# Attentional factorization machine: another head, and another place for transposes and grams

**Trace summary.** One profiled execution on the slowest core, in us unless ns is written; L12 is line 12 of the kernel. 1 busy time (PEld: TensorE's weight loads), 2 busy tenths in 40 slices (PEclk: granted clock), 3 DMA queues, 4 the chain that ended last, 5 costly groups with the idle time before them and its releaser, 6 DMA issues.

```text
span 824.0 us, 26357 instructions
## 1 busy us (share of the span) xinstructions
PE 767.5 (93%) x10550; PEld 277.6 (34%) x10550; DVE 720.3 (87%) x1226; ACT 629.6 (76%) x674; POOL 551.4 (67%) x537
## 2 busy tenths in 40 slices
PE   0358988999999999999999999999999999999998
PEld 0123323333333333333333333333333333333332
DVE  3357978899999999999999999999999999999994
ACT  0246767888988878888888788888887888888785
POOL 5367777767766676667666766776667667766720
PEclk9969999999999999999999999999999999999999
DMA  7933231111111111111111111111111111111000
GB/s 244 251 42 25 23 23 28 28 25 24 24 22 23 19 25 22 23 24 23 23 23 19 24 23 22 24 23 22 23 20 24 22 22 26 22 22 23 12 1 1
DMA packets 20029, 27.57 MB, mean 33 GB/s; under 512 B 10026, under 2 KB 10148, under 8 KB 20004
## 3 DMA queue, kind: packets, MB, share of 16 engines
q0 software_dynamic: 16896, 17.07, 15.8%
q1 hardware_dynamic: 2165, 9.94, 3.1%
q10 hardware_dynamic: 942, 0.22, 0.1%
HBM read 20.59 MB, written 6.61 MB: 33 GB/s over the span
## 4 chain that ended last, share of the span: by engine, by line
PE 84%; DMA 8%; POOL 5%; issue 2%; ACT 1%; DVE 0%; ACTq 0%; POOLq 0%
PE Z L627 50%; PE SG L644 25%; POOL rows L328 5%; PE SG L658 4%; DMA rows<-in_L_rec_emb_v_dram,idx 4%; DMA rows<-table,joint_idx 4%; PE Z L589 4%; ACT H L562 0%; DMA idx_raw<-in_r_x_dram 0%; PE Z L722 0%; ACT pV L507 0%; PE Z L701 0%; ACT y_sb L573 0%; ACTq L261 0%; ACT w_all L514 0%
## 5 line engine op out<-in xcount | busy, mean ns | idle before, releaser
L481 DVE TENSOR_TENSOR X<-V 128x992 f32<-128x992 f32 (+15 forms) x1024 | 635.3, 692 | 31.9 <-ACT V L536 20.9
L328 POOL DMA_INDIRECT rows<-table,joint_idx x496 | 515.5, 1039 | 211.3 <-issue 140.4
L562 ACT ACTIVATE H<-Z,bias 128x992 f32<-128x992 f32 x512 | 515.7, 1093 | 107.7 <-PE Z L627 105.0
L627 PE MATMUL Z<-X,w_sb 64*64 64x496 f32 x4096 | 465.3, 589 | 5.8 <-DVE X L481 3.3
L627 PEld LDWEIGHTS Z<-X,w_sb 64*64 64x64 f32 x4096 | 145.7, 132 | 278.0 <-issue 274.3
L644 PE MATMUL SG<-H,score_w 128*32 128x496 f32 x2048 | 232.6, 583 | 0.0
L644 PEld LDWEIGHTS SG<-H,score_w 128*32 128x32 f32 x2048 | 56.8, 109 | 166.0 <-issue 92.6
L507 ACT ACTIVATE pV<-V,pmask 128x1024 f32<-128x1024 f32 x64 | 84.3, 1320 | 0.1
L451 DVE TENSOR_TENSOR prod<-SG,gram 128x496 f32<-128x496 f32 x32 | 21.6, 674 | 51.2 <-PE SG L644 51.2
L496 ACT COPY V<-Z 128x1024 f32<-128x1024 f32 x31 | 31.4, 1013 | 40.3 <-PE Z L589 40.3
L658 PEld LDWEIGHTS SG<-V,pV 128*32 128x32 f32 x4096 | 44.6, 109 | 24.8 <-issue 20.2
(11 more groups left out here) (50 smaller groups left out, 47.6 us busy)
## 6 DMA issues: line engine op xcount, KB each, us to landing
rows<-table,joint_idx POOLq DMA_INDIRECT x496, 3.6
table<-joined SPq DMA_DIRECT2D x8, 792.0 KB
H<-in_L_rec_emb_v_dram SPq DMA_DIRECT2D x4, 768.0 KB, 9.0
rows<-in_L_rec_emb_v_dram,idx POOLq DMA_INDIRECT x16, 7.8
w_all<-in_L_rec_w_dram,idx POOLq DMA_INDIRECT x16
idx_raw<-in_r_x_dram SPq DMA_DIRECT2D x2, 64.0 KB, 1.9
idx_raw<-in_r_x_dram ACTq DMA_DIRECT2D x2, 64.0 KB, 2.2
table<-tail SPq DMA_DIRECT2D x2, 54.7 KB
```

What stands on the lines that cost most here:

```text
L328: pool.indirect_dma_start(out=rows[t % 2][:, g * FILL_M + m, half, c0:c1], out_offset=None, in_=source, in_offset=bass.IndirectOffsetOnAxi ...
L481: last_one = nc.vector.tensor_tensor(xo, vj, vi, ALU.mult)
L562: nc.scalar.activation(H[:, s % H_SLOTS, :, COLS * g:COLS * g + COLS], Z[:, z_slot(t, r), :, 0:COLS], ACT.Relu, bias=bias[:, 0:1]).then_in ...
L627: done = nc.tensor.matmul(Z[64 * par:64 * par + 64, z_slot(t, r), half, 0:COLS], w_sb[k, :], X[k, s % X_SLOTS, par, GROUP * g:GROUP * g + ...
```

**Old kernel.**

| what | value |
|---|---|
| median of 3 runs | 824.18 us (821.02 to 827.26) |
| profiled execution: time, span | 825.99 us, 824.0 us |
| busy over the span | TensorE 767.5, VectorE 720.3, ScalarE 629.6, GpSimd 551.4 us |
| TensorE busy in 0-20, 20-40, 40-60, 60-80 us | 0.00, 7.71, 9.55, 17.41 us |
| TensorE busy in 80-100, 100-120, 120-140, 140-160 us | 19.52, 16.98, 17.81, 19.06 us |
| TensorE busy in 205-400 and 400-600 us | 194.41 and 199.43 us |
| VectorE, ScalarE busy in 400-600 us | 187.50, 166.05 us |
| granted TensorE clock, mean of the span | 0.99 |

**Task.**

```python
V = emb_v[x]                                   # 32 x 2048 x 64
iu, ju = np.triu_indices(32, k=1)
VV = V[iu] * V[ju]                             # 496 pairs
hid = relu(einsum('pbk,kh->pbh', VV, at_w) + at_b)
score = einsum('pbh,ho->pbo', hid, at_h)
pooled = sum(VV * score, axis=0)
logit = pooled @ p + w0 + sum(w1[x], axis=0)
prob = sigmoid(logit)
```

**Modification.**

- The turn stands ahead of round 12 in all fills, and the grams of a fill stand in that fill, after round 5, no longer at the end of the fill ahead.
- On VectorE, weigh stands ahead of round 13, the masking of the gram ahead of 14, the sum ahead of 15 (before: 10, 8, 12). On ScalarE one half of pV is made ahead of round 15 and the other ahead of round 1 of its own fill.
- Fills 0 and 1 gather from the given tables. Both copies of the joined table are stored piece by piece together, and every later fill uses both. Fill 1's w1 values are gathered at the end.
- ScalarE, not VectorE, joins the table; VectorE, not ScalarE, copies V of fill 0. The three small vectors come in as rows and are turned by TensorE. The tail of the table is split in 4 runs of 53 rows, not 53 of 4.
- While gathers wait on single lanes, four are in flight, not three; this holds for two fills, not four.
- One fill is written out ahead of the loop, not three.

```diff
-TURN_BEFORE, LATE_TURN = 6, 12
-LATE_FILLS = (1, 2)
+TURN_BEFORE = 12
+SCALE_AFTER_TURN, SCALE_IN_OWN = 15, 1
+WEIGH_BEFORE, MASK_BEFORE, SUM_BEFORE = 13, 14, 15
+GRAMS_AFTER = 5
-TAIL_RUN = 4
-PLAIN_FILLS = 1
+TAIL_RUN = 53
+PLAIN_FILLS = 2
-COPIES, SPREAD_FROM = 2, 4
+COPIES = 2
-LANES, IN_FLIGHT, HELD_FILLS = 4, 3, 4
+LANES, HELD_FILLS = 4, 2
...
             for k in range(PIECES):
                 sp.wait_ge(rows_joined[k], 1)
-                store_piece(sp, 0, k)
+                for n in range(COPIES):
+                    store_piece(sp, n, k)
...
-            pool.wait_ge(idx_ready, 4)
-            pool.wait_ge(table_stored[0], 16 * (PIECES + 1))
+            pool.wait_ge(idx_ready, 2)
             gather(1)
+            pool.wait_ge(spread_ready, 1)
+            pool.wait_ge(table_stored, 16 * COPIES * (PIECES + 1))
             pool.wait_ge(first_turned, 2)
             gather(2)
...
                     if first and r in (0, STEPS // 2):
+                        first_keep_v(g)
                         dve.wait_ge(first_v, g + 1)
-                    if r == 8:
+                    if first and r == 2:
+                        loaded_consts()
+                    if r == WEIGH_BEFORE and not first:
+                        weigh(t - 1, 1 - parity)
+                    if r == MASK_BEFORE:
                         mask_gram(t, parity)
-                    if r == 10 and not first:
-                        weigh(t - 1, 1 - parity)
-                    if r == 12 and not first:
+                    if r == SUM_BEFORE and not first:
                         sum_pairs(t - 1)
...
+                    if not first and r == SCALE_IN_OWN:
+                        keep_pv(t, parity, 1)
                     if not last and not first:
-                        late = turn_before(t) == LATE_TURN
-                        if r == turn_before(t):
+                        if r == TURN_BEFORE:
                             keep_v(t + 1, 1 - parity)
-                        if r == (14 if late else 12):
+                        if r == SCALE_AFTER_TURN:
+                            keep_w1(t + 1, 1 - parity)
                             keep_pv(t + 1, 1 - parity, 0)
-                            keep_w1(t + 1, 1 - parity)
-                        if r == (15 if late else 14):
-                            keep_pv(t + 1, 1 - parity, 1)
...
-                    if r == turn_before(t) and not first and not last:
-                        pe.wait_ge(hid_ready, ROUNDS * t + turn_before(t) - Z_SLOTS + 1)
+                    if r == TURN_BEFORE and not first and not last:
+                        pe.wait_ge(hid_ready, ROUNDS * t + TURN_BEFORE - Z_SLOTS + 1)
                         turn(t + 1, 1 - parity)
...
-                    if first and r == 5:
-                        grams(0, 0)
...
-                    if r == ROUNDS - 1 and not last:
-                        grams(t + 1, 1 - parity)
+                    if r == GRAMS_AFTER:
+                        grams(t, parity)
```

More of the change, by code:

```diff
@@ L81, in run_of, with z_slot, z_before @@
     return bass.AP(tile.tensor, offset, [list(tile.ap[0])] + dims)
[L84 to L91, removed]
+def z_slot(r):
+    return (r if r < TURN_BEFORE else r + 1) % Z_SLOTS
 TURN_SLOT = TURN_BEFORE % Z_SLOTS
-def z_before(t, r):
+def z_before(r):
     if r == 2:
@@ L102, in z_before @@
         return r - 2
-    return r - 2 if turn_before(t) <= r < turn_before(t) + 2 else r - 3
+    return r - 2 if TURN_BEFORE <= r < TURN_BEFORE + 2 else r - 3
 def afm_kernel(nc, r_x, emb_v, at_w, at_b, at_h, p, w0, w1, out):
@@ L129, in afm_kernel @@
         w_sb = sb("w_sb", [128, HID])
-        bias = sb("bias", [128, 1])
-        hcol = sb("hcol", [128, 1])
-        pcol = sb("pcol", [128, 1])
+        vectors = sb("vectors", [3, 128])
+        columns = sb("columns", [128, 3])
+        bias, pcol, hcol = [columns[:, n:n + 1] for n in range(3)]
         pmask = sb("pmask", [128, 2])
@@ L192, in afm_kernel @@
         w1_joined = sem("w1_joined")
-        table_stored = [sem(f"table_stored{n}") for n in range(COPIES)]
+        table_stored = sem("table_stored")
         copy_chain = sem("copy_chain")
@@ L196, in afm_kernel @@
         w_loaded = sem("w_loaded")
-        h_loaded = sem("h_loaded")
-        p_loaded = sem("p_loaded")
-        bias_loaded = sem("bias_loaded")
+        vectors_loaded = sem("vectors_loaded")
+        columns_ready = sem("columns_ready")
+        columns_kept = sem("columns_kept")
         w0_loaded = sem("w0_loaded")
@@ L236, in over_fills @@
             fill(0, 0, True, False)
-            fill(1, 1, False, False)
-            fill(2, 0, False, False)
-            with eng.Fori(3, FILLS - 2, 2) as t:
+            with eng.Fori(1, FILLS - 2, 2) as t:
                 fill(t, 1, False, False)
@@ L270, in store_piece @@
         def store_piece(eng, n, k):
-            eng.dma_start(piece(copy(n), k), joined[:, k * PIECE:(k + 1) * PIECE, :]).then_inc(table_stored[n], 16)
+            eng.dma_start(piece(copy(n), k), joined[:, k * PIECE:(k + 1) * PIECE, :]).then_inc(table_stored, 16)
         def store_tail(eng, n):
-            eng.dma_start(last_rows(copy(n)), tail[:, :, :]).then_inc(table_stored[n], 16)
+            eng.dma_start(last_rows(copy(n)), tail[:, :, :]).then_inc(table_stored, 16)
         @block.sync
@@ L283, in _ @@
             sp.dma_start(tail[:, :, 1:1 + EMB], last_rows(emb_v)).then_inc(tail_loaded, 16)
+            sp.dma_start(w0_sb[:, :], w0.to_broadcast([QUARTERS, 1])).then_inc(w0_loaded, 16)
             sp.wait_ge(w1_joined, 4)
@@ L286, in _ @@
                 sp.wait_ge(rows_joined[k], 1)
-                store_piece(sp, 0, k)
+                for n in range(COPIES):
+                    store_piece(sp, n, k)
             sp.wait_ge(tail_loaded, 16)
[L289 to L293, removed]
+            for n in range(COPIES):
+                store_tail(sp, n)
             sp.wait_ge(y_ready, 1)
@@ L316, in gather @@
                     for m in range(FILL_M):
-                        if paced and g == 0 and m == 0:
-                            pool.wait_ge(gram_ready, t - 1)
-                        elif paced and m % 2 == 0:
+                        if paced and m % 2 == 0:
                             pool.wait_ge(z_ready, ROUNDS * (t - 2) + GROUP_AFTER[2 * g + m // 2])
@@ L322, in gather @@
                             n = GATHERS * t + 2 * (FILL_M * g + m) + half
-                            if held and n >= IN_FLIGHT:
-                                pool.wait_ge(rows_landed[(n - IN_FLIGHT) % LANES], 16 * ((n - IN_FLIGHT) // LANES + 1))
+                            if held and n >= LANES:
+                                pool.wait_ge(rows_landed[n % LANES], 16 * (n // LANES))
                             col = (2 * half + g) * NM + t * FILL_M + m
@@ L348, in _ @@
             for t in range(3, FILLS):
-                if t == SPREAD_FROM:
-                    pool.wait_ge(spread_ready, 1)
-                    pool.wait_ge(table_stored[1], 16 * (PIECES + 1))
                 pool.wait_ge(rows_turned, t - 2)
-                pool.wait_ge(w1_kept, 2 * (t - 1 - PLAIN_FILLS))
+                if t - 2 >= PLAIN_FILLS:
+                    pool.wait_ge(w1_kept, 2 * (t - 1 - PLAIN_FILLS))
                 gather(t, paced=True)
@@ L378, in _ @@
                                         ).then_inc(idx_ready, 1)
[L381 to L388, removed]
+            dve.wait_ge(columns_ready, 1)
+            nc.vector.tensor_copy(columns[:, :], Z[:, 0, 0, 0:3]).then_inc(columns_kept, 1)
             nc.vector.memset(score_w[:, :, :], 0.0).then_inc(score_w_cleared, 1)
@@ L404, in _ @@
             dve.wait_ge(idx_ready, 4)
-            spread = joint_idx[:, :].rearrange("p (a m) -> p a m", m=NM)[:, :, SPREAD_FROM * FILL_M:NM]
+            spread = joint_idx[:, :].rearrange("p (a m) -> p a m", m=NM)[:, :, PLAIN_FILLS * FILL_M:NM]
             nc.vector.tensor_scalar(spread, spread, copy_at[:, 0:1], None, ALU.add).then_inc(spread_ready, 1)
@@ L419, in _, with loaded_consts, first_keep_v @@
             nc.vector.tensor_scalar(upper_first[:, :], upper[:, :], first_half[:, :], None, ALU.mult).then_inc(mask_chain, 1)
[L420 to L432, removed]
+            def loaded_consts():
+                dve.wait_ge(mask_chain, 6)
+                dve.wait_ge(columns_kept, 1)
+                for half in range(2):
+                    rng = slice(64 * half, 64 * half + 64)
+                    last = nc.vector.tensor_copy(pmask[rng, half:half + 1], pcol[rng, :])
+                last.then_inc(pmask_ready, 1)
+                dve.wait_ge(score_w_cleared, 1)
+                for half in range(2):
+                    rng = slice(64 * half, 64 * half + 64)
+                    own = slice(HALF_FIELDS * half, HALF_FIELDS * half + HALF_FIELDS)
+                    last = nc.vector.tensor_scalar(score_w[rng, :, own], own_step[rng, :, own], hcol[rng, 0:1], None, ALU.mult)
```

(64 more changed lines are left out.)

**Predicted.** The prediction took a VectorE chain of 24.2 us a fill, over TensorE's 23.5, to bound the loop: 90 us to the turn of fill 2, 702 for 29 periods and 38 to the end gave 830 us, range 817 to 838.

**Effect.** Slower: a run takes 4.1% more time than it did.

The changed kernel takes 858.72 us (median of 8 runs, 858.13 to 860.29) against 824.65 (8 runs, 821.02 to 827.26): a ratio of 1.041, 95% interval 1.039 to 1.044, so 34 us slower.

The account below looks back on a forecast made before the run.

Parts of the forecast that it names:

- The direction: Whole kernel: 0.7% slower; chances 0.39 slower by over 1%, 0.47 within 1%, 0.14 faster by over 1%.
- the place (the loop, not the head): Loop: period of 24.2 us a fill against TensorE's 23.5; head: turn of fill 2 at 90 us against 93.24.
- chain around VectorE: Loop, turn to next turn: VectorE's start, 14 rounds, weighing, masking, then TensorE's scores of steps 0 to 2, 24.2 us a fill.
- TensorE's own work: Loop: a fill without a gap needs 23.5 us on TensorE, less than VectorE's chain.
- ScalarE's second half of pV delays TensorE: Loop, between the relus of rounds 0 and 1: a delay of about as much inside the same period, hardly adding.
- from the turn to the masked gram: Loop, VectorE: 2.15 us to start, 17.35 for 14 rounds, 0.67 weighing, 1.33 masking.
- The turn of fill 2: End of the head: put at 90 us by estimate, against 93.24 in the kernel before.
- From that of fill 31 to the end: Last fill: 24.2 us to its third score step and about 14 to the end, 38 us.
- The 29 fills between: Loop from the turn of fill 2: 29 periods of 24.2 us, 702 us.
- The head: Ahead of the loop: same table bytes and gathers share the DMA engines, but fill 1 no longer waits for the table.
- The rival: Loop and head: VectorE's lead covers the mask, period stays 23.5 us, shorter head shows in full, about 809 us; no separate chance.

**Why the prediction was wrong.**

The prediction said 830 us, 0.7% slower; measured were 858.72, 4.1% slower. The direction and the place (the loop, not the head) were right, the size was not.

**The main cause.** The new order puts ScalarE's second half of pV (the scaled V for the grams, 1.29 us) between the relus of rounds 0 and 1. TensorE has three Z slots, and round 4 reuses the slot of round 1. So it waits in every fill for a relu that pV has pushed back: 1.05 us at round 4, and the six rounds take 6.54 us where they took 5.34. Moving that one instruction ahead of the relu of round 0, and nothing else, took the time from 858.72 to 836.49 us: 22 of the 34 us lost.

**The second cause.** The new order puts the grams into the middle of a fill, where GpSimd issues gathers, and it drops the wait that had held the first gathers of a fill until the grams were done. Grams with gathers issued inside them mostly took about 1.85 us, those without 1.30. With the second group of gathers held until the grams were done, and nothing else changed, the time was 846.64 us, 12 us less. The prediction had no term for this.

**The step that failed.** The prediction formed a chain around VectorE of 24.2 us a fill (turn, 14 rounds of products, weighing, masking, then TensorE's scores ahead of the next turn), 0.7 above the 23.5 of TensorE's own work. It held that ScalarE's second half of pV delays TensorE "by about as much inside the same period, so it hardly adds". The chain itself was sized well: from the turn to the masked gram 21.76 us were measured against 21.5. But the other path, TensorE's own work with its delays, was longer: the old 23.6 us, 1.2 more for the rounds behind pV and 0.24 more for the grams (54.0 us in 32 fills, before 46.4) make 25.1, against 25.06 measured. So the delay by pV was taken for some 0.7 us and was 1.2, and the gathers inside the grams had no term. Of two paths that run beside each other the longer counts: the prediction took TensorE's for no longer than VectorE's, and TensorE's was the longer one. With pV moved alone the same sum comes out again: the rounds are 0.4 us longer than before, not 1.2, and 23.63 + 0.4 + 0.24 = 24.27 stands against 24.26 measured. Masking two rounds earlier alone left the time at 859.42 us and the period at 25.18, which rules VectorE's chain out as the cause of the longer period. That the chain lies just beneath is shown by the combinations: with pV moved and the gathers held off, the kernel took 831.86 us and TensorE waited 18 times for the masked gram; with the earlier mask added it took 819.64.

**The sum, term by term.** The turn of fill 2 was put at 90 us and started at 90.10. From that of fill 31 to the end were 38 us forecast and 856.5 - 817.85 = 38.7 measured. The 29 fills between were put at 24.2 us each, 702 us, and took 817.85 - 90.10 = 727.8. So 26 of the 28.7 us that the forecast was short lie in the period of the loop.

**The head.** The prediction held that the new head helps, since fill 1 no longer waits for the table. That is right, but little came of it: with the old head under the new order the kernel took 861.01 us, 2.3 us more than the changed kernel. That also shows that the loss is the order's, since the order alone made the kernel before 36 us slower.

**The rival.** The prediction's strongest case for the other side (VectorE's lead covers the mask, the period stays at 23.5 us, about 809 us) was half true: VectorE's lead did cover the mask, by 0.75 us in the fill shown, but the period rose for another reason.

The Trainium skill, "Perfetto Trace Analysis", section Optimization Strategy, says that the same gap repeated on the engine that should be saturated can mean too few buffers for the next tile. The trace agrees as to the sign, with some one us of waiting at round 4 of each fill for one of three Z slots. It parts from it as to the cure: here the slots stayed three and another place for one ScalarE instruction removed the gap.

**What to carry to other kernels.**

When several paths through a loop come out within a few per cent of each other, price each of them to the same precision before calling one the limit: an instruction of 1.3 us on an engine that is only three quarters busy cost 22 us here, because it stood between two results that a ring of three slots was waiting for. An edit that gains nothing by itself may be the next limit (the earlier mask: 0 us alone, 12.2 us behind the two others, 8.5 of them in the loop), so test it again once the limit above it is gone. And where the time doesn't move, see whether two effects cancel: alone, the earlier mask gained 3.7 us ahead of the turn of fill 3 and lost 3.4 in the 28 fills behind it. Ask of each wait in the old order what it kept apart, before a new order drops it.

**What the runs showed of the hardware that was not expected.**

TensorE's gram stretch (128 small matmuls with a weight load each, 1.30 us) is stretched to about 1.85 us when GpSimd starts gathers inside it; holding the gathers off restores 1.30 us in 23 of 29 fills. Slow are the grams inside which a gather starts; one that is already under way doesn't slow them: in six fills of the changed kernel one long gather ran from well ahead of the grams until behind them, and these grams took 1.30 us. The scores ahead of the grams, which are longer matmuls, show no such thing: they take 1.87 us with gathers starting beside them, and the same with GpSimd held. Why the small ones suffer isn't shown by any run. The Trainium skill, "Runtime: NRT & Kernel Launch", section Instruction fetch mechanics, says that a sequencer fetches its next instructions through a DMA queue of its own while it executes the current ones, and that the cost is mostly hidden; whether that is what the gathers disturb, no run here shows.

Six gathers of the changed kernel after 100 us, 100 to 126 us apart, took 12.7 us each instead of about 1, and none took above 2 us in the same stretch of the kernel before. The one at 497.93 us began inside a run of VectorE's products that started at 493.99 and lasted 15.80 us, and ended 0.8 us behind it:

```profile
493.99 15.80 DVE L473 TENSOR_TENSOR X<-V 128x992 f32<-128x992 f32 x26 [2.90 <-ACT V L488]
...
497.93 12.69 POOL L320 DMA_INDIRECT rows<-table,joint_idx  x1 [1.92 <-ACT w_all L506]
...
509.71 0.66 DVE L440 TENSOR_TENSOR prod<-SG,gram 128x496 f32<-128x496 f32 x1
```

All six ended 0.90 or 0.91 us after the start of VectorE's weighing, the first other instruction behind such a run. With weighing, masking and summing two rounds earlier, seven such gathers took 10.27 us, not 12.7, and ended 0.85 to 0.87 us after the start of the weighing. So their end follows the place of VectorE's weighing; why, and why most gathers beside the same products take 0.95 us, is open. The gathers have time to spare, and the six fills were if anything shorter (about 24.6 us from turn to turn, most others 25.1 to 25.4): no gather then starts inside their grams.
